# Six-layer attention stage: score maxima and exponentials over two PSUM banks at once, with a new slot table

### Which function is being tuned?

```python
def _attn(q, k, v, mask):                      # self: 512 queries x 512 keys; cross: 512 x 77
    scores = jnp.einsum('bqhd,bkhd->bhqk', q, k) / np.float32(np.sqrt(HD))
    scores = jnp.where(mask[:, None, None, :], jnp.float32(-jnp.inf), scores)
    w = jax.nn.softmax(scores, axis=-1)
    return jnp.einsum('bhqk,bkhd->bqhd', w, v)
for i in range(NL):                            # NL = 6, H = 16 heads, HD = 8, D = 128, B = 2
    xn = _adaln(x, noise_emb, n1_w[i], n1_b[i])
    q, k, v = jnp.split(xn @ qkv_w[i].T, 3, axis=-1)
    q = _rope(q.reshape(B, L, H, HD))
    k = _rope(k.reshape(B, L, H, HD))
    x = x + _attn(q, k, v.reshape(B, L, H, HD), src_mask).reshape(B, L, D) @ so_w[i].T
    xn = _adaln(x, noise_emb, n2_w[i], n2_b[i])
    ...
    x = x + a                                  # cross attention over the 77 context rows
    xn = _adaln(x, noise_emb, n3_w[i], n3_b[i])
    h = jax.nn.gelu(xn @ f1_w[i].T + f1_b[i], approximate=False)
    x = x + (h @ f2_w[i].T + f2_b[i])
```

### Which lines change?

The maximum becomes one VectorE instruction over both banks (1024 columns a partition) and the exponential one ScalarE instruction over both. TensorE signals once a tile, after its second matmul, and waits once a tile, for the whole of the tile before. The slot table has 52 slots in place of 48, with scores, transposed scores, weighted sums and some of the other work placed anew. The banks, the ring and the matmuls themselves are the same.

```diff
--- before.py
+++ after.py
@@ -1319,28 +1319,28 @@
 
 TILES = 32
 GROUPS = TILES // 2
-WINDOW = 48
+WINDOW = 52
 
 
 S_AT = [1, 2, 2, 3, 4, 5, 5, 6, 7, 8, 9, 11, 12, 13, 14, 15,
-        16, 17, 18, 20, 22, 23, 24, 25, 26, 27, 28, 28, 28, 29, 30, 31]
-ST_AT = [12, 13, 14, 15, 16, 17, 18, 19, 20, 21, 22, 23, 24, 25, 26, 27,
-        28, 29, 30, 31, 32, 33, 34, 34, 36, 36, 37, 38, 40, 41, 41, 43]
-W_AT = [15, 17, 19, 21, 22, 26, 27, 29, 31, 33, 35, 36, 38, 40, 44, 45]
+        16, 17, 18, 19, 21, 22, 24, 25, 26, 27, 28, 28, 28, 29, 30, 31]
+ST_AT = [12, 13, 14, 15, 16, 17, 18, 19, 20, 21, 22, 23, 25, 26, 27, 28,
+        29, 30, 31, 32, 33, 34, 35, 35, 37, 37, 38, 39, 41, 42, 43, 45]
+W_AT = [15, 17, 19, 21, 22, 26, 28, 30, 32, 34, 36, 37, 39, 41, 45, 47]
 A_SPLIT = [6, 15, 25, 31]
-A_TURN = [8, 17, 27, 33]
-A_COPY = [21, 29, 36, 45]
-A_TURN_BACK = [23, 31, 40, 48]
-
-
-C_CT, C_OUT, C_STATS2, C_NORM2, C_HT2, C_CQ = 1, 3, 3, 3, 5, 6
+A_TURN = [7, 17, 26, 33]
+A_COPY = [21, 30, 37, 47]
+A_TURN_BACK = [23, 33, 41, 50]
+
+
+C_CT, C_OUT, C_STATS2, C_NORM2, C_HT2, C_CQ = 1, 2, 3, 3, 5, 6
 C_MAX = [7, 8, 9, 10, 11, 12, 13, 14]
 C_TURN_MAX = 15
-C_ST = [15, 16, 17, 18, 19, 20, 22, 23]
-C_PV = [17, 19, 21, 24]
-C_TURN_X = [18, 20, 22, 25]
-C_CT2, C_OUT2, C_STATS3, C_NORM3, C_HT3, C_FF1, C_FF1B, C_FF2 = 27, 27, 27, 27, 28, 29, 29, 30
-C_STATS1, C_NORM1, C_HT1, C_Q, C_K, C_SPLIT1, C_SPLIT2 = 32, 32, 36, 37, 38, 39, 41
+C_ST = [15, 16, 17, 18, 19, 20, 21, 22]
+C_PV = [17, 19, 22, 23]
+C_TURN_X = [18, 21, 23, 24]
+C_CT2, C_OUT2, C_STATS3, C_NORM3, C_HT3, C_FF1, C_FF1B, C_FF2 = 25, 27, 27, 27, 28, 29, 29, 30
+C_STATS1, C_NORM1, C_HT1, C_Q, C_K, C_SPLIT1, C_SPLIT2 = 32, 32, 36, 38, 41, 41, 44
 
 
 T_KX = [4, 7, 10, 13, 16, 19]
@@ -1474,13 +1474,13 @@
                     q, pq, t = tile_of(i)
                     if i == 0:
                         pe.wait_ge(stacked, (n + 1) * 16 * 2 * len(COMBOS))
+                    if n or i:
+                        pe.wait_ge(max_done, n * TILES + i)
                     for hp in range(2):
-                        if n or i:
-                            pe.wait_ge(max_done, 2 * (n * TILES + i) + hp - 1)
-                        pe.matmul(ps[:, S_BANK + hp, :],
-                                  lhsT=qs[side(hp, MAX_ROW), b, 2 * q + pq, t * P:(t + 1) * P],
-                                  rhs=ks[side(hp, MAX_ROW), b, 2 * q + pq, :], start=True, stop=True)\
-                            .then_inc(s_done, 1)
+                        last = pe.matmul(ps[:, S_BANK + hp, :],
+                                         lhsT=qs[side(hp, MAX_ROW), b, 2 * q + pq, t * P:(t + 1) * P],
+                                         rhs=ks[side(hp, MAX_ROW), b, 2 * q + pq, :], start=True, stop=True)
+                    last.then_inc(s_done, 1)
 
                 def turn_max(n, q):
                     pe.wait_ge(nm_ready, n * QUADS + q + 1)
@@ -1495,18 +1495,18 @@
                     q, kt, pq = tile_T_of(j)
                     if j % 8 == 0:
                         pe.wait_ge(max_stacked, (n * QUADS + q + 1) * 32)
+                    if n or j:
+                        pe.wait_ge(exp_done, n * TILES + j)
                     for hp in range(2):
-                        if n or j:
-                            pe.wait_ge(exp_done, 2 * (n * TILES + j) + hp - 1)
-                        pe.matmul(ps[:, ST_BANK + hp, :],
-                                  lhsT=ks[side(hp, HALF), b, 2 * q + pq, kt * P:(kt + 1) * P],
-                                  rhs=qs[side(hp, HALF), b, 2 * q + pq, :], start=True, stop=True)\
-                            .then_inc(st_done, 1)
+                        last = pe.matmul(ps[:, ST_BANK + hp, :],
+                                         lhsT=ks[side(hp, HALF), b, 2 * q + pq, kt * P:(kt + 1) * P],
+                                         rhs=qs[side(hp, HALF), b, 2 * q + pq, :], start=True, stop=True)
+                    last.then_inc(st_done, 1)
 
                 def weigh(n, g):
                     b = n % B
                     q, kt = divmod(g, TB)
-                    pe.wait_ge(exp_done, 2 * (n * TILES + 2 * g + 2))
+                    pe.wait_ge(exp_done, n * TILES + 2 * g + 2)
                     if g == 0:
                         pe.wait_ge(va_ready, (n + 1) * (TB - 1))
                         drained(pe, ("v", n))
@@ -1882,13 +1882,12 @@
             def _(act):
                 def exps(n, j):
                     q, kt, pq = tile_T_of(j)
+                    act.wait_ge(st_done, n * TILES + j + 1)
                     g = n * 16 + j // 2
                     if g >= 2:
                         act.wait_ge(pv_done, g - 1)
-                    for hp in range(2):
-                        act.wait_ge(st_done, 2 * (n * TILES + j) + hp + 1)
-                        act.activation(prob[:, kt % 2, pq, hp, :], ps[:, ST_BANK + hp, :], ACT.Exp, scale=SCALE)\
-                            .then_inc(exp_done, 1)
+                    act.activation(prob[:, kt % 2, pq, :, :], ps[:, ST_BANK:ST_BANK + 2, :], ACT.Exp, scale=SCALE)\
+                        .then_inc(exp_done, 1)
 
                 def copy_sums(n, q):
                     act.wait_ge(pv_done, n * 16 + 4 * q + 4)
@@ -2028,13 +2027,12 @@
 
                 def row_max(n, i):
                     q, pq, t = tile_of(i)
-                    for hp in range(2):
-                        dve.wait_ge(s_done, 2 * (n * TILES + i) + hp + 1)
-                        dve.tensor_reduce(nm[:, q % 2, t, pq, hp:hp + 1], ps[:, S_BANK + hp, :], AX.X, ALU.max,
-                                          negate=True).then_inc(max_done, 1)
+                    dve.wait_ge(s_done, n * TILES + i + 1)
+                    dve.tensor_reduce(nm[:, q % 2, t, pq, :], ps[:, S_BANK:S_BANK + 2, :], AX.X, ALU.max, negate=True)\
+                        .then_inc(max_done, 1)
 
                 def split_max(n, q):
-                    dve.wait_ge(max_done, 2 * (n * TILES + 8 * q + 8))
+                    dve.wait_ge(max_done, n * TILES + 8 * q + 8)
                     if n or q >= 2:
                         k = n * QUADS + q - 2
                         arrived(dve, ("nmT", k // QUADS, k % QUADS))
```

### Where does the old version spend its time?

One profiled execution on the slowest core, in us unless ns is written; L12 is line 12 of the kernel. 1 busy time (PEld: TensorE's weight loads), 2 busy tenths in 40 slices (PEclk: granted clock), 3 DMA queues, 4 the chain that ended last, 5 costly groups with the idle time before them and its releaser, 6 DMA issues. The chain is left out here.

```text
span 3123.2 us, 31029 instructions
## 1 busy us (share of the span) xinstructions
PE 2484.5 (80%) x10964; PEld 950.8 (30%) x10964; DVE 1574.3 (50%) x3161; ACT 1114.5 (36%) x1840; POOL 359.4 (12%) x723
## 2 busy tenths in 40 slices
PE   5999797499985947888787878878788887865599
PEld 3333233233332412222223222222322222222244
DVE  2666756446664346535455454545445454521544
ACT  0333232022221314363444536344363634432121
POOL 0000000011101040120201112020111202001000
PEclk9999888699996977686877769677786968775799
DMA  2000000200000020000100000010000000001000
GB/s 107 1 1 1 1 1 11 99 1 1 1 1 1 0 80 1 21 21 1 35 1 21 15 21 22 1 35 1 21 15 21 21 1 21 1 1 64 21 1 7
DMA packets 37946, 54.26 MB, mean 17 GB/s; under 512 B 5121, under 2 KB 34594, under 8 KB 36258
## 3 DMA queue, kind: packets, MB, share of 16 engines
q1 hardware_dynamic: 37794, 52.28, 5.2%
HBM read 32.34 MB, written 0.52 MB: 11 GB/s over the span
## 5 line engine op out<-in xcount | busy, mean ns | idle before, releaser
L2033 DVE TENSOR_REDUCE C_nm<-ps 128x1 f32<-128x512 f32 x768 | 491.3, 684 | 385.8 <-PE ps L1480 376.7
L1890 ACT ACTIVATE C_prob<-ps 128x512 f32<-128x512 f32 x768 | 415.5, 593 | 317.5 <-PE ps L1501 294.3
L1480 PE MATMUL ps<-C_ks,C_qs 62*128 62x512 bf16 x768 | 253.6, 500 | 102.9 <-DVE C_nm L2033 84.6
L1501 PE MATMUL ps<-C_qs,C_ks 64*128 64x512 bf16 x768 | 213.9, 444 | 50.1 <-ACT C_prob L1890 41.5
L1516 PE MATMUL ps<-C_prob,C_va 128*32 128x512 f32 x1536 | 235.6, 695 | 0.2
L102 POOL TENSOR_TENSOR lnt<-rs 128x4 f32<-128x4 f32 x108 | 21.4, 198 | 1287.0 <-DVEq L2027 1281.3
L1480 PEld LDWEIGHTS ps<-C_ks,C_qs 62*128 62x128 bf16 x768 | 50.7, 97 | 365.8 <-DVE C_nm L2033 234.0
L1597 PE MATMUL ps<-C_kc,C_qx 32*128 32x308 f32 x384 | 122.3, 726 | 29.4 <-DVE C_nmx L2088 13.1
L1934 ACT ACTIVATE C_u<-ps,C_biasx 77x512 f32<-77x512 f32 x192 | 120.8, 678 | 68.3 <-PE ps L1624 61.7
L1620 PE MATMUL ps<-C_qx,C_kc 32*77 32x512 f32 x384 | 128.9, 750 | 20.5 <-ACT C_u L1934 11.7
L633 DVE TENSOR_REDUCE A_nm<-ps 128x2 f32<-128x1024 f32 x64 | 77.6, 1212 | 115.4 <-PE ps L416 115.3
(11 more groups left out here) (374 smaller groups left out, 4096.7 us busy)
## 6 DMA issues: line engine op xcount, KB each, us to landing
C_qs<-C_parts SPq DMA_DIRECT2D x72, 128.0 KB, 2.4
C_ks<-C_parts SPq DMA_DIRECT2D x72, 128.0 KB, 2.3
C_w<-in_C_w SPq DMA_DIRECT2D x6, 1090.0 KB, 5.0
D_w<-in_D_ew SPq DMA_DIRECT2D x8, 768.0 KB, 10.0
B_w<-in_B_ew SPq DMA_DIRECT2D x8, 514.0 KB, 9.5
normw<-in_norm_w SPq DMA_DIRECT2D x1, 2688.0 KB
A_w<-in_A_w SPq DMA_DIRECT2D x2, 1024.0 KB, 9.7
A_w<-in_A_w SPq DMA_DIRECT2D x2, 768.0 KB, 7.9
```

What stands on the lines that cost most here:

```text
L1480: pe.matmul(ps[:, S_BANK + hp, :], lhsT=qs[side(hp, MAX_ROW), b, 2 * q + pq, t * P:(t + 1) * P], rhs=ks[side(hp, MAX_ROW), b, 2 * q + pq, ...
L1501: pe.matmul(ps[:, ST_BANK + hp, :], lhsT=ks[side(hp, HALF), b, 2 * q + pq, kt * P:(kt + 1) * P], rhs=qs[side(hp, HALF), b, 2 * q + pq, :], ...
L1890: act.activation(prob[:, kt % 2, pq, hp, :], ps[:, ST_BANK + hp, :], ACT.Exp, scale=SCALE)\
L2033: dve.tensor_reduce(nm[:, q % 2, t, pq, hp:hp + 1], ps[:, S_BANK + hp, :], AX.X, ALU.max, negate=True).then_inc(max_done, 1)
```

### How fast was the old version?

| | before |
|---|---|
| median of the runs | 3133.25 us |
| the profiled execution: time, span | 3124.97 us, 3123.2 us |
| TensorE busy | 2484.5 us (80%) |
| VectorE busy | 1574.3 us (50%) |
| ScalarE busy | 1114.5 us (36%) |
| mean granted TensorE clock | 0.819 |
| first score matmul of one unit to that of the next | 1818.94 to 1953.88 us |

### What was expected?

Six-layer stage bound by TensorE in most slots, by engine handovers in the others; 5.6 us a unit lost less 2.5 given back leaves 3.1, times 12 = 37: 3133 + 37 = 3170 us, with 8 chances in 10 for 3090 to 3255 us.

### Did it help?

The edit cost 0.95% of the run time.

The changed kernel takes 3161.45 us (median of four runs, 3159.46 to 3163.52) against 3133.63 us before (3123.37 to 3136.57): 1.0095 times as long, with a 95% interval of 1.0071 to 1.0119. It is slower, by 28 us. The span of the profiled execution grew from 3123.2 to 3157.7 us, 34.5 us, and all of it in the six-layer stage: from its first score matmul to the start of its last feed-forward product (L1651) it is 2867.16 - 1166.78 = 1700.4 us before and 2902.60 - 1165.98 = 1736.6 us after.

What follows compares the result with a forecast made beforehand.

Steps and rivals of the forecast that it cites:

- 37 us slower: Whole kernel: a loss of 3.1 us a unit, times 12 units, added to 3133 us, giving 3170 us.
- 5.6 us a unit for handovers: Transposed scores of the last dozen slots and a unit's first scores: an estimated eight exposed tiles cost 5.6 us a unit.
- 2.5 given back by the table: The new table's four more slots, spreading the tiles, and the saved instruction time give back perhaps 2.5 us a unit.
- the 3.1: Loss left per unit, in us, after what is given back is taken off the cost of exposed tiles.
- The wide instructions save about 0.1 us a tile.: Maxima and exponentials: the wide form saves ScalarE about 0.1 us a tile and VectorE about as little.
- One handover a tile costs 0.7 us where tiles stand back to back: Back-to-back tiles: 1.03 us exponential, about 0.4 matmuls, two handovers of about 0.2; some 1.85 us in place of 1.14.
- Between other matmuls it costs nothing.: Cross-attention scores start without a wait; ahead of the feed-forward, TensorE's 2.99 us idle for GpSimd's normalisation hides three tiles.

### Why was the prediction right, and where it wasn't?

The main cause of the 28 us is where the new slot table puts work around one wait, that of the transposes for the next unit's first normalisation; the granted clock comes on top. GpSimd's chain ends 15.3 us after the feed-forward's second product in both kernels. The new table leaves TensorE idle for 2.44 us in place of 1.08 ahead of that moment, and 8 tiles of transposed scores and 6 weighted sums are still to do behind it in place of 6 and 5. From there to the next unit's first context transpose, ten units take 255.6 us in place of 201.7, 54 us more. All the rest of the ten units gives back 21 us, nearly all of it in the cross-attention, where tiles were taken out (269 matmuls in place of 286 up to the context transpose, by the trace); so the ten units take 33 us more. The run that shows it: with two tiles and one weighted sum put back ahead of the wait, three numbers of the table, the stretch took 202.9 us and the changed kernel 3121.9 us, 0.9985 times the kernel before (0.9955 to 1.0016). The opposite move in the kernel before made it 1.0321 times as long.

How much of it is the clock: behind the longer wait the engine starts at half clock, and these stretches have 124 us at half clock in place of 67. At 0.31 us for each (the same 95 matmuls took 25.31 us at a granted clock of 0.77 and 21.66 at 1.00) that is 18 of the 54 us. The other part stands at full clock too: with six extra matmuls put into each of the three waits for a normalisation, which kept the clock up, the stretch took 17.9 us in the kernel before and 21.7 in the changed one. Over the whole six-layer stage the changed kernel has 85 us more at half clock, 927 in place of 842, but this sum can't be priced as one: 42 of the 85 us lie between the second context transpose and the third normalisation, where in the kernel before 10 us at half clock in place of 46 changed nothing (118.7 us either way).

The extra matmuls bring the two kernels level: the changed kernel took 3114.5 us with them, 0.9949 times the kernel before without (0.9918 to 0.9980), and the kernel before with them 3128.7 us, 1.0013 times (0.9983 to 1.0044). That is not a change without cost at like clock. Their times at half clock in all are nearly alike (774 and 750 us), but in the cross-attention up to its context transpose the changed kernel has 60 us less of it, worth 25 us at the 0.41 us for each that was measured there, while its stretches behind the first normalisation stay 44 us longer.

The Trainium skill, in "TensorE: Matmul & The Clock Gate", section "HAM oscillation — how this bites in real kernels", puts the price at half of the throttled time, which would make the 85 us an estimated 42 us; the measured prices are less, 0.31 to 0.44, and nothing in the kernel before ahead of the third normalisation, for which TensorE waits anyway. For a matmul kernel with small M that waits for its DMAs the same section advises to restructure the loop, so that more of the work is done before the wait and the engine stays warm. The run with two tiles and a weighted sum put back ahead of the wait goes the same way, with 855 us at half clock in place of 927.

The points of the prediction:

- The direction and size, 37 us slower, came out (28 us), but the closeness is luck: 5.6 us a unit for handovers less 2.5 given back by the table made the 3.1, and the ten units show 3.3 in which the handovers have next to no part and the table is the loss.
- "The wide instructions save about 0.1 us a tile." It is 0.06: VectorE's busy time on the maxima fell from 491.3 to 469.0 us and ScalarE's on the exponentials from 415.5 to 392.7, over 384 tiles each, and back-to-back tiles of the paired code start 1.51 us apart with wide instructions and 1.57 with two narrow ones. With the narrow instructions put back, all else as changed, the kernel took 3207.6 us, 46 us more by the medians, but mostly by the clock: its cross-attentions take as long as the changed kernel's where the time at half clock is alike (59.6 us up to the context transpose, with 30 us of it), and 69.5 us where it is 53.
- "One handover a tile costs 0.7 us where tiles stand back to back, 1.85 us in place of 1.14, on eight tiles a unit." The mechanism holds, the size doesn't: it measured 1.51 us, 0.37 more. The pair of matmuls and both handovers fit in 1.51 - 1.02 = 0.49 us, where the sum had put 0.8. The term of 5.6 us a unit is too large by more than the factor of two that this makes: with the paired code on the old table, the stretch that holds most of these tiles took 18.7 us at full clock against 17.9, and 202.8 us over ten units against 201.7. Of the 36 us that this kernel took more over ten units about 14 are left for the handovers, 1.4 a unit, once the clock is taken off at the measured prices.
- "Between other matmuls it costs nothing." Right: TensorE's doubled waits (126 to 251 us for both kinds) are mostly bookkeeping, as busy and idle time of the score matmuls grew by 27 us only. In the cross-attention the paired code on the old table took 63.8 and 68.0 us where the kernel before took 63.8 and 68.1, at the same granted clocks (0.76 and 0.71). On the new table single-bank exponentials gained nothing (3165.4 us).
- "The new table gives back 2.5 us a unit." This step failed: the table is the loss. The single-bank code with the new table took 3176.6 us, 1.0156 times the kernel before (1.0116 to 1.0197), with 249.4 us behind the first normalisation's wait over ten units and not 201.7. The paired code with the old table took 3175.6 us, 1.0161 times (1.0115 to 1.0207), and both together make 1.0095. So the paired kernel does get 14 us faster with the new table by the medians, 21 by the ratios; but that is the sum of 53 us lost behind the wait and 53 won in the cross-attention over ten units, and 39 of those won are the clock (94 us less at half clock up to the context transpose, at 0.41). With the new table in place the paired code costs nothing at like clock: 59.6 us up to the context transpose against 59.8 with single banks, and 25.3 us behind the wait with 12 us at half clock against 25.0 with 11.
- Granted clock was no term of the sum at all. By the division above it is not the largest cause, but it is why the two halves of the change do not add up: each half alone spends more time at half clock in the cross-attention (441 and 454 us over ten units) than the two together (395).

What stays open: how the clock's level is decided. The cross-attention of one kernel gets 7 or 29 us at half clock in different units of one execution, and which it gets moved with every change of the table or the code. The division of the 28 us between moved work and clock is worked out from stretches of one execution each; no run held the clock alike in every stretch.

### What carries over to other kernels?

When tiles are moved between slots, look for the waits that a slow chain on other engines sets, here GpSimd's normalisation 15.3 us after the feed-forward's second product. Work ahead of such a wait is free; the same work behind it is paid for (3.8 us a unit here at full clock), and a longer idle stretch can cost a second time by the clock behind it (1.5 us). A static table and a handover are one thing: measure them apart and together before keeping either, and compare stretches of like granted clock before putting a difference down to waits, or to the clock.

### What did the runs show of the hardware?

Extra matmuls made a kernel faster: 210 of 512 columns (six for each of 35 normalisations), put into idle time, took 47 us by the medians off the changed kernel (3161.5 to 3114.5 us). The same cross-attention instructions take 32.88 or 42.37 us in different units of one execution, at a granted clock of 0.89 or 0.66, with TensorE busy for 30.12 and 40.34 us of it: the engine can be at half clock for much of a stretch in which it is booked as hardly ever idle. The price of such time depends on the stretch: 0.31 to 0.44 us for each us where TensorE sets the pace, and nothing, in the kernel before, ahead of the third normalisation, where 46 and 10 us at half clock went with the same 118.7 us over ten units. And a pair of matmuls that waits for its banks in between is booked as busy: TensorE's busy time fell from 2484.5 to 2415.4 us in a kernel that got slower.
